# Routing chain of a fused attention and mixture-of-experts kernel, put in another order on its engines

## The chip, the cores and the metric

The kernel runs on one core of a Trainium2 chip. Times are device microseconds (us) of one execution; the time of a kernel is the median of its timed runs, and one further execution is profiled. The engines are TensorE (PE: matmuls and transposes; its weight loads are shown as PEld), VectorE (DVE), ScalarE (ACT), GpSimd (POOL) and SyncE (SP, which only issues DMAs here). Every engine works off its own program in order; they meet at semaphores.

## What is computed

```python
x = L0_attn_x                      # (4, 512, 128): 2048 tokens of 128 numbers
xn = _layernorm(x, axis=-1)
s = attention(xn)                  # causal, one head of 128, scores = (xn WQ')(xn WK')' * SCALE
# the feed-forward part, on the same xn:
#   xf  = xn * rsqrt(mean(xn**2) + 1e-6) * scale
#   ids = argmin over 8 centroids of  |xf|^2 + |c|^2 - 2 xf.c
#   a, g = split(xf @ up_w[id]);  y = (a * silu(g)) @ down_w[id]
g = silu(y + xn)
x = x + s * g
```

Each token goes to one expert of eight, that of the nearest centroid. `up_w` is 8 x 128 x 512, `down_w` 8 x 256 x 128, all in f32. `scale` holds 128 numbers, one for each feature.

## The kernel before, in words

The 2048 tokens are NT = 16 tiles of 128, in B = 4 batches of TB = 4 tiles. The work has four stages. The order on every engine is written out by hand, as the order of the calls at the end of each engine's block.

**First stage: normalise and project.** For each batch, DVE takes moments and normalises three tiles, ACT the fourth (`xn`, the right half of `rows_out`). PE transposes them, ACT copies the transposes to `xnT` (L391). `project_values` multiplies them by `wvc` = [values' weights, centroids] into a bank of `vd_banks`, and `project_norms` (L894) adds one more column there, |xn * scale|^2, from ACT's squares of the transposed tokens (`square_xT`, L401, tile `xs_sq`) and a column of ones. ACT copies the whole to `values` (L395, semaphore `values_ready`). PE makes `zT` for the scores from `xnT` and `qk` (`project_queries`, L877), and ACT copies it out (`copy_z`, L361), after a load of the table for Exp (L357). POOL multiplies the normalised tokens by the rms factor (L326, tile `xf`), as soon as DVE's reciprocal (L567, `stats_ready`) is there, and SP stores them batch by batch to `rows_dram` (L273).

**Second stage: the route.** It is a chain on DVE with two visits to PE. `choose_experts` (L575 to L595) makes distances, the minimum, and a one-hot of the expert (`onehot`, L594). PE's `rank_tokens` (L923, L924) counts with two matmuls; DVE's `place_tokens` (L601 on) turns the counts into every token's place in the order by expert, and builds one-hots of the place's lane (`hot_lane`, L598, 128 x 2048) and tile (`hot_tile`, `hot_val`). PE's `invert_order` (L930, 16 matmuls) turns them round, and `read_order` (L630) writes `token_of`. From then on POOL gathers the 16 tiles of rows by token (L334, it waits for `xf_stored` of all batches as well).

`link(instruction, meanwhile)` issues an instruction of the chain, then the work named `meanwhile`, and then waits for the first. The pair list (`list_runs`, `run_bounds`, `run_tile_bounds`, `count_tiles`, `count_pairs`, `sum_pairs`, `begin_pairs`, `shift_tiles`) and the first masks stand in such places. `list_pairs` and `place_pairs` finish the list: which tile meets which expert, PAIRS = 23 of them, read by PE and DVE into registers.

Beside the route runs attention for the score tiles 0 to 7 (EARLY = 8): `scores(n)` on PE (L945, L947), `mask_zeros(n)` (L706, tile `pen`) and `find_max(n)` (L715, tile `prob`, semaphore `masked_ready`) on DVE, `exponentiate` (L443) on ACT, `transpose_prob` (L957) on PE, `copy_probT` (L368) on ACT, `weigh_values` (L978) on PE. Tile n is (n mod 4 + 1) x 128 wide.

**Third stage: the pair loop.** For every pair PE does 8 passes of L1046 (up), a transpose of a gathered tile (L1017, in the first 14 steps) and 4 passes of L1065 (down), with ACT's Silu (L477) and DVE's products (L779, L798, L805) beside it. Step 0 needs `masked_ready` of tile 7, the numbers of the pairs and the first `up_cur`.

**Fourth stage:** scatter of the gates by POOL (L339), their load by SP (L278), attention of tiles 8 to 15, the products and the output.

The functions that the change touches, as they stand before:

Of the kernel before, what the change touches and what calls it, by code (L numbers as in the profile page):

```python
# [17 lines left out]
ALU = mybir.AluOpType  # L18
ACT = mybir.ActivationFunctionType
# [9 lines left out]
def build(nc, x_in, wq_in, wk_in, wv_in, scale_in, cent_in, up_in, down_in, out, xf_dram, gate_dram):  # L29
# [13 lines left out]
    VD = D + E + 1  # L43
    assert D == P and S == 512 and H2 == 512 and TB == 4
# [8 lines left out]
    with ExitStack() as ctx:  # L53
# [41 lines left out]
        xs_sq = sb("xs_sq", [P, 2, S])  # L95
# [15 lines left out]
        nx = sb("nx", [P, NT])  # L111
# [52 lines left out]
        xs_sq_ready = sem("xs_sq_ready")  # L164
# [123 lines left out]
        def _(pool):  # L288
# [32 lines left out]

            pool.wait_ge(stats_ready, 1)
# [30 lines left out]
        def _(act):  # L353
# [19 lines left out]
            act.dma_start(scale[:, :], scale_in.rearrange("(p a) -> p a", a=1)).then_inc(small_loaded, 16)  # L373
            act.wait_ge(zeroed, 7)
# [23 lines left out]
            def square_xT(b):  # L398
                if b >= 2:
                    act.wait_ge(values_psum, b - 1)  # L400
                a.activation(xs_sq[:, b % 2, :], xnT_bank[b][:, :], ACT.Square, bias=0.0, scale=scale[:, 0:1]  # L401
                             ).then_inc(xs_sq_ready, 1)
# [54 lines left out]
            copy_z(1)  # L457
# [36 lines left out]
        def _(dve):  # L494
# [71 lines left out]
            dve.wait_ge(root_ready, B + 1)  # L566
            v.reciprocal(rroot[:, 1, :], root[:, 1, :]).then_inc(stats_ready, 1)  # L567
# [6 lines left out]

            def choose_experts():  # L575
# [3 lines left out]
                link(v.tensor_tensor(rt["ny"][:, :, :], over_tiles(ny[:, :]), over_experts(root[:, 1, :]), ALU.mult))  # L579
                dve.wait_ge(consts_made, 11)  # L580
                dve.wait_ge(values_ready, B)
                v.tensor_tensor(nx[:, :], values[:, :, D + E], rroot[:, 1, :], ALU.mult)
# [4 lines left out]
                link(v.tensor_reduce(dmin[:, :], rt["dist"][:, :, :].rearrange("p e i -> p i e"), AX.X, ALU.min),  # L587
                     lambda: mask_zeros(0))
                link(v.tensor_tensor(nearest[:, :, :], rt["dist"][:, :, :], over_experts(dmin[:, :]), ALU.is_equal),
                     lambda: find_max(0))  # L590
# [6 lines left out]
            def hot_lanes():  # L597
                v.tensor_tensor(hot_lane[:, :, :], place_parts[:, 0, :].unsqueeze(1).broadcast_to([P, P, NT]),  # L598
                                lane_no[:, :, :], ALU.is_equal).then_inc(hot_ready, 1)

            def place_tokens():  # L601
# [7 lines left out]
                                     rank_ps, ALU.add), list_runs)  # L609
                link(v.tensor_tensor(rt["pick"][:, :, :], rt["full"][:, :, :], onehot[:, :, :], ALU.mult), run_bounds)  # L610
                with nc.allow_low_precision(reason="places are whole numbers below 2^24"):
                    link(v.tensor_reduce(place[:, :], rt["pick"][:, :, :].rearrange("p e i -> p i e"), AX.X, ALU.add),
                         run_tile_bounds)
                v.tensor_scalar(place_parts[:, 1, :], place[:, :], T - P, None, ALU.bitwise_and)
                link(v.tensor_scalar(place_parts[:, 0, :], place[:, :], P - 1, None, ALU.bitwise_and), count_tiles)
                hot_lanes()
# [225 lines left out]
        def _(pe):  # L842
# [91 lines left out]
            def scores(n):  # L934
# [4 lines left out]
                if n == 0:  # L939
                    pe.wait_ge(xnT_ready, B)  # L940
# [160 lines left out]
```

## Time and profile before

| | us |
|---|---|
| median of 3 runs | 99.81 (98.17 to 100.72) |
| profiled execution, its own time | 96.87 |
| its span, first to last instruction | 95.1 |
| PE busy | 79.3 (83%) |
| DVE busy | 65.7 (69%) |
| ACT busy | 50.2 (53%) |
| POOL busy | 49.0 (52%) |
| mean granted TensorE clock | 0.978 |

Busy time is a sum over the span; what it is worth to shorten a piece of work is read from the stage it lies in. The profiled execution is 2.94 us below the median of the timed runs.

### The profile page before, as it was taken

The numbers are of one execution on the slowest core, as the hardware profiler recorded it, in microseconds if no ns is written. First come the engines' busy times: TensorE is split into PE (matmuls) and PEld (weight loads), VectorE is DVE, ScalarE is ACT, GpSimd is POOL, SyncE is SP. The second block draws the span as 40 slices with busy tenths as digits, with TensorE's granted clock in tenths as the row PEclk, the third lists the DMA queues.
The fourth block names the chain that finished last, engine by engine and source line by source line (L and its number), as shares of the span: only waits on it lengthen the run. The fifth ranks groups of instructions, "written<-read, shape, count | busy, mean of one in ns | idle before, by whom it ended". The sixth has DMA issues, their size and how long they took to land.

```text
span 95.1 us, 2081 instructions
## 1 busy us (share of the span) xinstructions
PE 79.3 (83%) x612; PEld 68.9 (72%) x612; DVE 65.7 (69%) x236; ACT 50.2 (53%) x141; POOL 49.0 (52%) x77
## 2 busy tenths in 40 slices
PE   0897997907996999299999999999999897999700
PEld 0886996705353866199999999999999765778500
DVE  0499972044489899758768867759775679786970
ACT  2347798282407486596253444753444369777200
POOL 6990002991000087777778301777678775039900
PEclk9999999997599999999999999999999999999998
DMA  1972999999400013333333400012111111285356
GB/s 36 292 198 58 313 287 374 363 331 347 142 0 0 0 48 93 110 105 98 110 110 110 121 0 0 28 55 60 48 36 55 55 55 55 71 229 152 110 146 185
DMA packets 11914, 11.86 MB, mean 125 GB/s; under 512 B 1016, under 2 KB 9600, under 8 KB 11904
## 3 DMA queue, kind: packets, MB, share of 16 engines
q1 hardware_dynamic: 10464, 8.59, 29.2%
q0 software_dynamic: 1280, 3.15, 11.2%
q8 instruction: 5, 0.08, 0.4%
q14 instruction: 5, 0.04, 0.1%
q10 hardware_dynamic: 160, 0.00, 0.1%
HBM read 7.54 MB, written 4.19 MB: 123 GB/s over the span
## 4 chain that ended last, share of the span: by engine, by line
PE 50%; DVE 14%; ACT 10%; DMA 10%; issue 7%; POOL 3%; SPq 2%; DVEq 0%
PE banks L1046 22%; PE banks L1065 9%; PE banks L877 5%; DMA x<-in_L_attn_x_dram 4%; DMA gate_tok<-gate_dram 4%; PE banks L945 3%; POOL gate_dram L339 3%; PE banks L978 3%; DVE bn L521 3%; DMA gate_dram<-gate,token_of 2%; PE banks L894 2%; PE banks L957 2%; DVE rows_out L545 2%; DVE pen L706 2%; SPq L278 2%
## 5 line engine op out<-in xcount | busy, mean ns | idle before, releaser
L1046 PE MATMUL banks<-rowsT,up_cur 128*128 x184 | 24.4, 276 | 0.6 <-issue 0.6
L334 POOL DMA_INDIRECT rows<-rows_dram,token_of x16 | 15.6, 972 | 16.1 <-DVE token_of L630 11.5
L1046 PEld LDWEIGHTS banks<-rowsT,up_cur 128*128 128x128 f32 x184 | 22.4, 192 | 0.8 <-issue 0.8
L339 POOL DMA_INDIRECT gate_dram<-gate,token_of x16 | 15.9, 997 | 10.8 <-ACT gate L484 10.2
L477 ACT ACTIVATE silu_g<-banks 128x256 f32<-128x256 f32 x23 | 8.8, 383 | 16.3 <-PE banks L1046 16.3
L945 PE MATMUL banks<-xnT,zT 128*128 128x128 f32 (+3 forms) x32 | 12.3, 478 | 2.9 <-ACT zT L361 2.8
L1065 PE MATMUL banks<-down,hidT 128*128 x92 | 14.0, 277 | 0.3 <-DVE rows L805 0.3
L798 DVE TENSOR_TENSOR hidT<-banks,silu_g 128x256 f32<-128x256 f32 x23 | 9.7, 421 | 6.5 <-ACT silu_g L477 6.4
L779 DVE COPY up_cur<-up 128x512 f32 x23 | 10.1, 443 | 3.6 <-PE banks L1046 3.0
L1065 PEld LDWEIGHTS banks<-down,hidT 128*128 128x128 f32 x92 | 12.0, 192 | 0.5 <-issue 0.5
L978 PE MATMUL banks<-values,probT 128*128 128x128 f32 x80 | 11.8, 279 | 0.0
L978 PEld LDWEIGHTS banks<-values,probT 128*128 128x128 f32 x80 | 10.2, 192 | 0.7 <-ACT probT L368 0.7
L326 POOL TENSOR_SCALAR rows_out<-rows_out,rroot 128x128 f32<-128x128 f32 x16 | 5.8, 377 | 9.0 <-DVE rroot L567 9.0
L443 ACT ACTIVATE prob<-prob,neg_max 128x128 f32<-128x128 f32 (+3 forms) x16 | 8.9, 554 | 2.4 <-DVE neg_max L715 2.4
L957 PE MATMUL banks<-ident,prob 128*128 128x128 f32 x40 | 7.3, 281 | 2.6 <-ACT prob L443 2.0
L706 DVE TENSOR_SCALAR pen<-banks 128x128 f32<-128x128 f32 (+3 forms) x16 | 7.8, 486 | 1.9 <-PE banks L947 1.9
L368 ACT ACTIVATE probT<-banks 128x128 f32<-128x128 f32 (+3 forms) x16 | 6.9, 429 | 4.2 <-PE banks L957 4.2
L945 PEld LDWEIGHTS banks<-xnT,zT 128*128 128x128 f32 x32 | 5.3, 200 | 5.1 <-issue 4.4
L805 DVE SCALAR_TENSOR_TENSOR rows<-banks,pair_mask,rows 128x128 f32 x23 | 7.9, 343 | 0.8 <-PE banks L1065 0.5
L957 PEld LDWEIGHTS banks<-ident,prob 128*128 128x128 f32 x40 | 4.5, 141 | 5.3 <-ACT prob L443 3.5
L715 DVE CUSTOM_DVE_ANT_0 prob<-banks,pen 128x128 f32<-128x128 f32 (+3 forms) x16 | 7.8, 490 | 0.4
L849 PE MATMUL banks<-ident_bf 128*128 128x128 bf16 x40 | 3.9, 283 | 2.8 <-POOL causal L302 2.8
(133 smaller groups left out, 127.1 us busy)
## 6 DMA issues: line engine op xcount, KB each, us to landing
up<-in_L_ffn_up_w_dram SPq DMA_DIRECT2D x1, 2048.0 KB, 11.5
rows_dram<-rows_out SPq DMA_DIRECT2D x4, 512.0 KB, 4.3
x<-in_L_attn_x_dram SPq DMA_DIRECT2D x4, 256.0 KB, 3.7
gate_tok<-gate_dram SPq DMA_DIRECT2D x4, 256.0 KB, 3.8
out_dram<-gate_tok SPq DMA_DIRECT2D x3, 256.0 KB, 2.4
rows<-rows_dram,token_of POOLq DMA_INDIRECT x16, 2.8
gate_dram<-gate,token_of POOLq DMA_INDIRECT x16, 2.2
out_dram<-gate_tok SPq DMA_DIRECT2D x1, 192.0 KB, 2.6
```

The costliest lines, as they stand in the source:

```text
L334: g.indirect_dma_start(rows[:, t, :], None, rows_dram, bass.IndirectOffsetOnAxis(token_of[:, t:t + 1], 0)).then_inc(gathered[t], 16)
L339: g.indirect_dma_start(gate_dram, bass.IndirectOffsetOnAxis(token_of[:, t:t + 1], 0), gate[:, t, :], None).then_inc(scattered, 16)
L443: a.activation(prob[:, n % 4, 0:w], prob[:, n % 4, 0:w], ACT.Exp, bias=neg_max[:, n:n + 1], scale=-1.0, accum_out=row_sum[:, n:n + 1]).the ...
L477: a.activation(silu_g[:, t % 2, :, :], up_bank[t % 2][:, H:H2].rearrange("p (c i) -> p c i", c=HC), ACT.Silu).then_inc(silu_ready, 1)
L706: v.tensor_scalar(pen[:, n % 2, 0:w], score_bank[n % 3][:, 0:w], 0.0, MASKED, ALU.is_equal, ALU.mult).then_inc(pen_ready, 1)
L779: v.tensor_copy(up_cur[:, t % 3, :], up[:, bass.ds(up_starts[t], H2)]).then_inc(up_cur_ready, 1)
L798: v.tensor_tensor(hidT[:, t % 3, :, :], up_bank[t % 2][:, 0:H].rearrange("p (c i) -> p c i", c=HC), silu_g[:, t % 2, :, :], ALU.mult).then ...
L945: m.matmul(score_bank[n % 3][:, 0:w], zT[:, n * P:(n + 1) * P], xnT[:, b * S:b * S + w], start=True, stop=False)
L957: last = m.transpose(probT_bank[n % 2][:, j * P:(j + 1) * P], prob[:, n % 4, j * P:(j + 1) * P], ident[:, :])
L978: last = m.matmul(where, probT[:, b % 2, j, q * P:(q + 1) * P], values[:, b * TB + j, 0:D], start=(j == 0), stop=(j == q))
L1046: last = m.matmul(up_bank[t % 2][:, c * P:(c + 1) * P], up_cur[:, t % 3, c * P:(c + 1) * P], tile_at(rowsT, tiles[t]), start=True, stop=True)
L1065: last = m.matmul(down_bank[t % 2][:, 0:D], hidT[:, t % 3, c, :], down[:, bass.ds(down_starts[t] + c * D, D)], start=(c == 0), stop=(c == ...
```

## The change

DVE's and PE's hand-written orders around the route are rewritten, and the norm |xn * scale|^2 of the batches 2 and 3 is computed elsewhere.

- For batches 2 and 3 ACT's squares and PE's `project_norms` go. POOL multiplies these tokens by `scale_row`, a copy of `scale` on all partitions that a new DMA on ACT's queue loads, and DVE sums the squares tile by tile (`sum_squares`, eight times), four of them ahead of the rms reciprocal (`invert_rms`) and four behind.
- `normalise(3)`, the rms root and `copy_z(0)`, `copy_z(1)` come earlier on ACT; the Exp table is loaded after the two copies.
- On DVE no mask and no piece of the pair list stands inside the chain. One mask pair (tile 0) stands between `onehot` and `place_tokens`, one (tile 1) between the one-hots and `read_order`. The pair list follows in the gaps of the later masks.
- `hot_lane` is written in two halves, after `hot_val`; PE begins on the first.
- On PE both `project_queries(0)` and `(1)` come before the scores, the rank matmuls before `scores(2)`, and `invert_order` ahead of `scores(4)`.

```diff
+    ON_PE = 2
@@ POOL, ahead of the rms factor
+            pool.wait_ge(scale_row_loaded, 16)
+            for b in range(ON_PE, B):
+                pool.wait_ge(xn_ready, (b + 1) * ON_DVE)
+                pool.wait_ge(xn_ready_act, (b + 1) * (TB - ON_DVE))
+                g.tensor_tensor(xs[:, (b - ON_PE) * TB:(b - ON_PE + 1) * TB, :], xn[:, b * TB:(b + 1) * TB, :],
+                                scale_row[:, :].unsqueeze(1).broadcast_to([P, TB, D]), ALU.mult
+                                ).then_inc(xs_ready, 1)
@@ ACT
+            act.dma_start(scale_row[:, :], scale_in.rearrange("(a d) -> a d", a=1).broadcast_to([P, D])
+                          ).then_inc(scale_row_loaded, 16)
...
             square_xT(1)
+            normalise(3)
             copy_values(0)
-            normalise(3)
             copy_xT(2)
             copy_values(1)
+            act.wait_ge(ratio_ready, 1)
+            a.activation(root[:, 1, :], st["ratio"][:, :], ACT.Sqrt, bias=rms_eps[:, 0:1]).then_inc(root_ready, 1)
+            copy_xT(3)
             act.wait_ge(qk_psum, 1)
             a.activation(qk[:, :], bank[7][:, P:P + D], ACT.Copy).then_inc(qk_ready, 1)
-            copy_xT(3)
-            square_xT(2)
-            act.wait_ge(ratio_ready, 1)
-            a.activation(root[:, 1, :], st["ratio"][:, :], ACT.Sqrt, bias=rms_eps[:, 0:1]).then_inc(root_ready, 1)
-            square_xT(3)
             copy_values(2)
             copy_values(3)
+            copy_z(0)
+            copy_z(1)
             act.wait_ge(tables_loaded, 1)
             load_table(ACT.Exp)
-            copy_z(0)
@@ DVE
+            def sum_squares(i):
+                k = i - ON_PE * TB
+                dve.wait_ge(xs_ready, k // TB + 1)
+                if k >= 2:
+                    dve.wait_ge(norm_ready, k - 1)
+                v.tensor_tensor_reduce(xs_out[:, i % 2, :], xs[:, k, :], xs[:, k, :], 1.0, 0.0, ALU.mult, ALU.add,
+                                       norms[:, i:i + 1]).then_inc(norm_ready, 1)
...
             def hot_lanes():
-                v.tensor_tensor(hot_lane[:, :, :], place_parts[:, 0, :].unsqueeze(1).broadcast_to([P, P, NT]),
-                                lane_no[:, :, :], ALU.is_equal).then_inc(hot_ready, 1)
+                for half in (slice(0, NT // 2), slice(NT // 2, NT)):
+                    v.tensor_tensor(hot_lane[:, :, half],
+                                    place_parts[:, 0, half].unsqueeze(1).broadcast_to([P, P, NT // 2]),
+                                    lane_no[:, :, half], ALU.is_equal).then_inc(hot_ready, 1)
...
+            for i in range(ON_PE * TB, (ON_PE + 1) * TB):
+                sum_squares(i)
+            invert_rms()
+            for i in range((ON_PE + 1) * TB, NT):
+                sum_squares(i)
             choose_experts()
+            mask_zeros(0)
+            find_max(0)
+            place_tokens()
+            list_runs()
             mask_zeros(1)
+            run_bounds()
             find_max(1)
-            place_tokens()
+            run_tile_bounds()
+            read_order()
             mask_zeros(2)
+            count_tiles()
             find_max(2)
-            read_order()
+            count_pairs()
             mask_zeros(3)
+            sum_pairs()
             find_max(3)
-            attend(4, 0, EARLY)
+            begin_pairs()
+            mask_zeros(4)
+            shift_tiles()
+            find_max(4)
             list_pairs(5)
@@ PE
             project_values(2)
-            project_norms(2)
+            project_values(3)
             pe.wait_ge(qk_ready, 1)
             project_queries(0)
-            project_values(3)
-            project_norms(3)
+            project_queries(1)
...
             scores(0)
             scores(1)
-            project_queries(1)
+            rank_tokens()
             scores(2)
-            rank_tokens()
-            attend(3, 0, EARLY)
             project_queries(2)
             project_queries(3)
-            attend(4, 0, EARLY)
+            attend(3, 0, EARLY)
             invert_order()
-            for n in range(5, EARLY):
+            for n in range(4, EARLY):
                 attend(n, 0, EARLY)
```

PE's queue between the first projections and the rank matmuls, before (`vd_banks` and `zT` banks are both `banks`; the brackets name the semaphores):

```order
L877 MATMUL banks<-xnT,qk 128x512 [waits qk_ready]
L887 MATMUL banks<-wvc,xnT 128x136 [waits values_ready,xnT_ready]
L894 MATMUL banks<-ones,xs_sq 128x1 [waits xs_sq_ready]
L945 MATMUL banks<-xnT,zT 128x128 [waits zT_ready0,xnT_ready,consts_made]
L945 MATMUL banks<-xnT,zT 128x256
L877 MATMUL banks<-xnT,qk 128x512
L945 MATMUL banks<-xnT,zT 128x384 [waits values_ready]
L923 MATMUL banks<-onehot,not_before 128x128 [waits zT_ready1,onehot_ready]
L924 MATMUL banks<-onehot,ones_bf 128x128
```

and now, up to the matmuls that turn the order round:

```order
L914 MATMUL banks<-xnT,qk 128x512 [waits qk_ready]
L914 MATMUL banks<-xnT,qk 128x512
L982 MATMUL banks<-xnT,zT 128x128 [waits zT_ready0,consts_made]
L982 MATMUL banks<-xnT,zT 128x256
L961 MATMUL banks<-onehot,not_before 128x128 [waits zT_ready1,onehot_ready]
L982 MATMUL banks<-xnT,zT 128x384 [waits values_ready]
L914 MATMUL banks<-xnT,qk 128x512 [waits zT_ready0]
L914 MATMUL banks<-xnT,qk 128x512 [waits values_ready]
L982 MATMUL banks<-xnT,zT 128x512 [waits masked_ready]
L994 MATMUL banks<-ident,prob 128x128 [waits values_ready,prob_ready]
L969 MATMUL banks<-hot_val,hot_lane 128x32 [waits hot_ready]
L969 MATMUL banks<-hot_val,hot_lane 128x32 x7
```

The rank matmuls have moved ahead of one score tile and one projection, the norms' matmuls of two batches are gone, and the sixteen matmuls into the order wait twice, once for each half.

DVE's queue from `onehot` to `read_order`, now (all pieces of the pair list but `list_runs` to `run_tile_bounds` come behind it):

```order
L617 TENSOR_TENSOR onehot<-expert_no,amin 128x128 [waits chain_step]
L727 TENSOR_SCALAR pen<-banks 128x128 [waits score_psum]
L736 ISA prob,neg_max<-banks,pen 128x128 [waits pen_ready]
L631 SCALAR_TENSOR_TENSOR rt_base<-ones,banks 128x128 [waits rank_psum]
L642 TENSOR_TENSOR hot_val<-hot_tile,token_no 128x512 [waits chain_step]
L622 TENSOR_TENSOR hot_lane<-place_parts,lane_no 128x128x8 x2
L658 COPY run<-rt_base 128x8
L727 TENSOR_SCALAR pen<-banks 128x256 [waits score_psum]
L736 ISA prob,neg_max<-banks,pen 128x256 [waits pen_ready]
L667 TENSOR_SCALAR run_i<-run_i 128x16 [waits chain_step]
L651 TENSOR_REDUCE token_of<-banks 128x16 [waits order_psum]
L727 TENSOR_SCALAR pen<-banks 128x384 [waits masked_ready,score_psum]
```

The mask of tile 2 used to stand ahead of `token_of` and is now behind it; the mask of tile 0 has left the distances' chain.

## Rows read from the trace of the kernel before

**Rows 1.** Page, clock line: 40 slices of 2.4 us, granted TensorE clock in tenths.

```profile
PEclk9999999997599999999999999999999999999998
```

**Rows 2.** Chain that ended last, in time: start us, us, what.

```profile
40.45 1.15 PE banks L1046 x8
...
51.29 0.89 PE banks L1046 x8
...
52.29 0.45 PE banks L1065 x4
```

**Rows 3.** Waits of DVE, 13 to 41 us: total us, times, longest.

```profile
DVE nx L582 <- ACT values L395: 3.7, 1, 3.7
DVE rroot L567 <- ACT root L432: 1.8, 1, 1.8
DVE rt_base L606 <- PE banks L924: 1.7, 1, 1.7
DVE pen L706 <- PE banks L947: 1.3, 1, 1.3
```

**Rows 4.** Timeline of DVE: start us, us, line, operation, tiles, idle before.

```profile
13.69 0.18 DVE L565 TENSOR_TENSOR st_ratio<-moment,st_inv 128x16 f32<-128x16 f32 x1
...
20.54 0.33 DVE L586 TENSOR_TENSOR rt_dist<-rt_dot,nx 128x128 f32<-128x128 f32 x1
...
23.87 0.23 DVE L594 TENSOR_TENSOR onehot<-expert_no,amin 128x128 bf16<-128x128 bf16 x1
...
26.55 0.42 DVE L606 TENSOR_TENSOR_SCAN rt_base<-ones,banks 128x128 f32<-128x128 f32 x1 [1.65 <-PE banks L924]
...
28.43 1.23 DVE L598 TENSOR_TENSOR hot_lane<-place_parts,lane_no 128x2048 bf16<-128x2048 int16 x1
...
30.44 0.17 DVE L658 TENSOR_TENSOR pairs_start<-pairs_end,pairs_of 128x8 f32<-128x8 bf16 x1
...
30.73 0.55 DVE L706 TENSOR_SCALAR pen<-banks 128x384 f32<-128x384 f32 x1
...
32.21 0.19 DVE L630 TENSOR_REDUCE token_of<-banks 128x16 int32<-128x32 f32 x1 [0.33 <-PE banks L930]
32.31 0.68 DVE L706 TENSOR_SCALAR pen<-banks 128x512 f32<-128x512 f32 x1
...
33.96 0.29 DVE L715 CUSTOM_DVE_ANT_0 prob<-banks,pen 128x128 f32<-128x128 f32 x1
...
38.56 0.69 DVE L715 CUSTOM_DVE_ANT_0 prob<-banks,pen 128x512 f32<-128x512 f32 x1
```

**Rows 5.** Timeline of PE, the same columns.

```profile
16.41 1.10 PE L877 MATMUL banks<-xnT,qk 128*128 128x512 f32 x2
...
22.04 0.46 PE L945 MATMUL banks<-xnT,zT 128*128 128x128 f32 x2 [2.81 <-ACT zT L361]
...
23.08 2.02 PE L877 MATMUL banks<-xnT,qk 128*128 128x512 f32 x2
```

**Rows 6.** Timeline of ACT.

```profile
14.27 0.60 ACT L391 ACTIVATE xnT<-banks 128x512 f32<-128x512 f32 x1
...
19.26 0.63 ACT L395 ACTIVATE values<-banks 128x548 f32<-128x548 f32 x1 [2.05 <-PE banks L894]
19.91 1.28 ACT L357 ACT_TABLE_LOAD   x1
```

**Rows 7.** Timeline of POOL.

```profile
16.02 5.78 POOL L326 TENSOR_SCALAR rows_out<-rows_out,rroot 128x128 f32<-128x128 f32 x16 [9.02 <-DVE rroot L567]
33.30 1.17 POOL L334 DMA_INDIRECT rows<-rows_dram,token_of  x1 [11.50 <-DVE token_of L630]
```

**Rows 8.** POOL's product of 128 x 512, line L346: duration ns min/median/max.

```profile
L346 POOL TENSOR_TENSOR gate_tok<-attn,gate_tok x2: 1277/1430/1582, 84.7 to 87.3; 128x512 f32<-128x512 f32 x2
```

**Rows 9.** SP's stores of the rows, line L273, the last issued at 21.8 us.

```profile
L273 SPq DMA_DIRECT2D rows_dram<-rows_out x4: 360/372/595, 17.6 to 21.8; - x4
...
DMA to landing us min/median/max: 4.2/4.3/4.5
```

More of the change, by code:

```diff
@@ L110, in build @@
         centT_sq = sb("centT_sq", [P, E])
-        nx = sb("nx", [P, NT])
+        scale_row = sb("scale_row", [P, D])
+        xs = sb("xs", [P, NT - ON_PE * TB, D])
+        xs_out = sb("xs_out", [P, 2, D])
+        norms, nx = sb("norms", [P, NT]), sb("nx", [P, NT])
         rt = {n: sb("rt_" + n, [P, E, NT]) for n in
@@ L565, in _, with invert_rms @@
             v.tensor_tensor(st["ratio"][:, :], moment[:, :, 1], st["inv"][:, :], ALU.mult).then_inc(ratio_ready, 1)
-            dve.wait_ge(root_ready, B + 1)
-            v.reciprocal(rroot[:, 1, :], root[:, 1, :]).then_inc(stats_ready, 1)
+            def invert_rms():
+                dve.wait_ge(root_ready, B + 1)
+                v.reciprocal(rroot[:, 1, :], root[:, 1, :]).then_inc(stats_ready, 1)
             def over_tiles(ap):
@@ L579, in choose_experts @@
                 link(v.tensor_tensor(rt["ny"][:, :, :], over_tiles(ny[:, :]), over_experts(root[:, 1, :]), ALU.mult))
+                dve.wait_ge(values_ready, ON_PE)
+                v.tensor_copy(norms[:, 0:ON_PE * TB], values[:, 0:ON_PE * TB, D + E]).then_inc(norm_ready, 1)
+                dve.wait_ge(norm_ready, NT - ON_PE * TB + 1)
+                link(v.tensor_tensor(nx[:, :], norms[:, :], rroot[:, 1, :], ALU.mult))
                 dve.wait_ge(consts_made, 11)
                 dve.wait_ge(values_ready, B)
[L582 removed]
                 link(v.scalar_tensor_tensor(out=rt["dot"][:, :, :],
@@ L586, in choose_experts @@
                 link(v.tensor_tensor(rt["dist"][:, :, :], rt["dot"][:, :, :], over_experts(nx[:, :]), ALU.add))
[L587 to L590, printed above, removed]
+                link(v.tensor_reduce(dmin[:, :], rt["dist"][:, :, :].rearrange("p e i -> p i e"), AX.X, ALU.min))
+                link(v.tensor_tensor(nearest[:, :, :], rt["dist"][:, :, :], over_experts(dmin[:, :]), ALU.is_equal))
                 link(v.tensor_tensor(nearest_no[:, :, :], nearest[:, :, :], expert_no[:, :, :], ALU.mult))
@@ L886, in project_values @@
                     t = b * TB + i
-                    m.matmul(vd_banks[b % 2][:, i // 2, i % 2 * VD:i % 2 * VD + D + E], xnT[:, t * P:(t + 1) * P],
-                             wvc[:, 0:D + E], start=True, stop=True)
+                    last = m.matmul(vd_banks[b % 2][:, i // 2, i % 2 * VD:i % 2 * VD + D + E],
+                                    xnT[:, t * P:(t + 1) * P], wvc[:, 0:D + E], start=True, stop=True)
+                if b >= ON_PE:
+                    last.then_inc(values_psum, 1)
             def project_norms(b):
@@ L893, in project_norms @@
                 for i in range(TB):
-                    last = m.matmul(vd_banks[b % 2][:, i // 2, i % 2 * VD + D + E:(i % 2 + 1) * VD],
-                                    xs_sq[:, b % 2, i * P:(i + 1) * P], ones[:, 0:1], start=True, stop=True)
+                    last = m.matmul(vd_banks[b][:, i // 2, i % 2 * VD + D + E:(i % 2 + 1) * VD],
+                                    xs_sq[:, b, i * P:(i + 1) * P], ones[:, 0:1], start=True, stop=True)
                 last.then_inc(values_psum, 1)
```

31 lines of the change are left out of this document (12 added, 19 removed).

## The prediction

> **What bounds the kernel now.** I read the chain that ended last first. Its longest unbroken piece is the pair loop on PE: from 40.45 us on the steps stand back to back, and one lasts 52.29 + 0.45 - 51.29 = 1.45 us [rows 2]. The change touches nothing from there on. So 95.1 - 40.45 = 54.65 us of the span stay, and the question is when step 0 starts.
>
> Step 0 needs the numbers of the pairs, the mask of tile 7 and the first `up_cur`, all DVE's. That mask ends at 38.56 + 0.69 = 39.25 [rows 4], and step 0 follows 1.2 us later. So I go to the waits of DVE between 13 and 41 us [rows 3]. Four count: 3.7 us for `values` (the last of ACT's four copies), 1.8 us for the rms root, 1.7 us for the rank matmuls, 1.3 us for the first scores. Behind `token_of` at 32.21 it hardly waits. DVE sets the start of the loop through these 8.5 us of idleness; with 0.33 us before `token_of` [rows 4] it is 8.8 us. What is cut out of them comes forward one for one, less what DVE gets to do in addition.
>
> Where the waits come from: `values` of batch 3 was copied at 19.26, having waited 2.05 us for PE [rows 6]. The first score waited 2.81 us for `zT` [rows 5], which stood behind that copy and a 1.28 us table load [rows 6]. After that pause the clock fell: the page grants full speed except in the slices from 22.8 to 26.4 us or so [rows 1], and one `project_queries` took 2.02 us there against 1.10 before [rows 5], the level of 1.2 GHz against that of 2.4. The rank matmuls came in this stretch, behind that projection and a score tile.
>
> **The change, part by part.** Each time is of this profiled execution.
>
> *Norms.* DVE is through with `st_ratio` at 13.87 [rows 4]. It then does eight `sum_squares` of 128 x 128. No such instruction is in this trace; the nearest is `find_max` of 128 columns, 0.29 us [rows 4]. With the reading of its sum I take 0.3 each, 2.4 in all (0.2 to 0.45 each: 1.6 to 3.6). POOL's products are 128 x 512; one took 1.28 to 1.58 [rows 8]. POOL is idle for 9.02 us there [rows 7]; the first can start when batch 2 is normalised, 12.1, and the two end at 12.1 + 2 x 1.43 = 15.0. So the first four sums run to 15.1, the reciprocal of the rms to 15.4, the last four to 16.6. POOL starts `xf` then, 0.5 us earlier than at 16.02 [rows 7].
>
> *Distances.* They need the last `values`. ACT copied the last `xnT` at 14.27 [rows 6] and does so at about 14.5 now, ahead of `qk` and without two squares. PE's projection of batch 3 follows at once, to 16.2, and `values` is there at 16.9. DVE comes to it at 17.3 (product with `ny`, copy of 8 norms, `nx`: 0.7). So this wait of 3.7 is gone, and so is that for the root. From `rt_dist` at 20.54 to the end of `onehot` at 23.87 + 0.23 = 24.10 it was 3.56 [rows 4], less the wait of 1.3 [rows 3] and 0.3 of mask work between: 2.0, and `rt_dot` ahead of it 0.4. So `onehot` is ready at 17.3 + 2.4 = 19.7 instead of 24.10. **4.4 us earlier.**
>
> *Ranks.* The two projections of queries end at 18.0 on PE, their copies on ACT at 17.9 and 18.7 (the table load behind them hits only Exp, which is first wanted at 20.3), the two scores at 18.95. The rank matmuls wait for `onehot` and are done at 20.0. In between DVE does the mask of tile 0, 0.6 us, to 20.25. The wait of 1.65 has become useful work.
>
> *Places.* From `rt_base` to `hot_lane` took 28.43 - 26.55 = 1.88 [rows 4] with pieces of the list between; I take 1.75, then `hot_tile` and `hot_val`, 0.65. `hot_lane` whole is 1.23 [rows 4]; a half costs between 0.6 (nothing lost) and 1.2 (nothing saved by halving). I take 0.65, since the inner run stays contiguous. Halves ready at 23.3 and 23.95. PE has scores 2 and 3 and two projections ahead, at full clock 0.9 + 1.9 + 1.1 (rows 5 have 1.10 for one projection, 0.97 of it before the next may start), so it is free at 23.8, and the order is ready at 24.9. DVE fills that with the mask of tile 1 (0.8) and pieces of the list (0.35) and reads the order at 25.1: `token_of` at 25.3 instead of 32.40, **7.1 us earlier**.
>
> *What has only been put off.* Behind `token_of` DVE now has the mask of tile 2 as well, 32.21 - 30.73 less the idle 0.33, 1.15 us [rows 4], and five pieces of the list of 0.17 each [rows 4], half hidden in the masks' own latency: 0.4. From there to the end of mask 7 it is 39.25 - 32.31 = 6.95, as before. Sum: 25.3 + 1.15 + 0.4 + 6.95 = 33.8, against 39.25. **Step 0 comes 5.4 us earlier**, at 35.0. Cross-check by idleness: 8.8 go; 2.4 (sums) + 0.25 (copy of norms, second half) + 0.35 (pieces no longer hidden) + 0.4 (idleness I leave) come in; 5.4 again.
>
> *Queues moved past.* The gathers wait for `token_of` and for the stores of all rows. The last store was issued at 21.8 and landed 4.3 to 4.5 later [rows 9], 26.2 at most. That is now the later of the two: it becomes the bound where `token_of` was. POOL took 0.9 us from `token_of` to the first gather (33.30 - 32.40, rows 7 and 4), so gathers start at 27.1, 6.2 us earlier, more than the loop's 5.4. They are no new bound. The `scale_row` DMA sits on ACT's queue before anything is wanted there; I cost it at nothing, and at 0.3 us if it delays `x`.
>
> **The sum.** 96.87 - 5.4 = 91.5 for an execution like the profiled one. That lies 2.94 below the median of the runs, so for the median 99.81 - 5.4 = **94.4 us**. The sum's own bounds: sums 0.8 cheaper or 1.2 dearer, halves up to 1.1 dearer, the pieces 0.4 either way, `x` 0.3: mostly 93.5 to 96.
>
> **Rivals.** *DVE and POOL hinder each other.* DVE's sums now run beside POOL's products and `xf`. The trace has one such meeting: `rt_dist` beside `xf` took 0.33 [rows 4], hardly more than the 0.29 of another 128 columns [rows 4], so I cost it at nothing. But if each waits for the other to end, the first sum stands until POOL's second product ends (15.0, 1.1 lost), and the last four each wait for an `xf` instruction of 5.78/16 = 0.36 [rows 7], near 1 us in all: 2.1 lost, 96.5 us. The Trainium skill has this as a rule: SBUF — State Buffer, section "SBUF: two separate sides", says that an instruction of VectorE with two inputs in SBUF and one of GpSimd that reads SBUF exclude each other for their whole length. By that rule the forecast would be this rival's 96.5; the row of `rt_dist` doesn't show it.
>
> *The masks' round trips.* Behind `token_of` the masks 3 to 7 need scores that need masks two tiles back, with Exp and transposes between on PE's queue. PE's work up to the transposes of the rows ends at about 32, DVE's list at 32.6: 0.6 us of slack. An Exp of 0.7 to 0.9 in series three times takes 2.2, 1.6 of it seen: 96.0 us.
>
> *It doesn't arrive.* The later stages could hold an end that doesn't move (a transfer, the gathers). Against it: everything behind step 0 hangs on the loop, and the loop on nothing earlier. 98.8 us if four fifths of it are lost.
>
> *Slower: TensorE's clock.* Before, it fell to 1.2 GHz after a pause of 2.81 us and gave half speed for some 3 us. The pauses I expect now are 0.8 us (before the ranks) and about 1.5 (register loads ahead of step 0, as before), so it should stay up. Should it be down when the loop starts, each step costs 1.45 us more; from four steps on (5.8 us) the kernel is slower than before, and six steps give 99.81 - 5.4 + 8.7 = 103.1 us. The Trainium skill, TensorE: Matmul & The Clock Gate, section "What's actually happening", says that the throttled state is the default and that activity releases it; the recovery inside dense work in these rows agrees.
>
> *More than forecast:* sums at 0.2 and no exposed list pieces, 93.2 us.
>
> **Chances.** Forecast 0.58; hindrance 0.15; round trips 0.12; more 0.06; doesn't arrive 0.05; clock 0.04. Range 92.7 to 97.4: it takes in the forecast, both rivals near it and the larger gain, and leaves out the last two and the far ends of the others. Faster by over 2% (below 97.8; 2% is about what a measurement of this kernel can tell): 0.87, the first four with a little taken off for their ends. Within 2%: 0.08. Slower: 0.05.
>
> **What would show it.** In the profile after: `onehot` at 19.7, `token_of` at 25.3, step 0 at 35.0, no long wait of DVE on `values`, the clock line without its dip near 23 us, the first gather near 27. Sums of squares over 0.45 us each speak for the hindrance; waits of DVE's `pen` for scores behind 26 us for the round trips. The prediction is wrong if step 0 comes forward by less than 4 us, or if 54.65 us behind it doesn't hold.

## The result: 3.0 us faster, a little over half of the forecast, and the profile after

| | before | changed |
|---|---|---|
| median | 98.01 us (96.23 to 100.72, 10 runs) | 94.97 us (93.05 to 96.50, 10 runs) |
| profiled execution, own time | 96.87 | 98.89 |
| its span | 95.1 | 97.1 |
| its mean granted TensorE clock | 0.978 | 0.916 |

The ratio is 0.963, with a 95% interval of 0.953 to 0.973. Ratios in this document compare only the fast runs of both kernels, those within 1.5% of the kernel's fastest, while medians are over all timed runs. The forecast was 94.4 us, inside 92.7 to 97.4. But it stood against a median of 99.81, from three runs; ten give 98.01. So the change brought 3.0 us and not 5.4. The right time came partly from a base that was 1.8 us too high.

The first profile of the changed kernel is a peculiar execution. Its clock line, from the page (40 slices, tenths of full speed), against [rows 1]:

```profile
PEclk9998555558999999999999999999999999999995
```

The level of 1.2 GHz lasts from the fourth slice to the tenth, about 9.5 to 22.6 us. Its DVE timeline at the start (start us, us, line, operation, tiles, idle before and releaser):

```profile
3.70 0.87 DVE L532 BATCH_NORM_STATS2 bn<-x 128x6 f32<-128x128 f32 x4 [3.70 <-DMA x<-in_L_attn_x_dram]
...
6.28 0.87 DVE L532 BATCH_NORM_STATS2 bn<-x 128x6 f32<-128x128 f32 x4 [1.29 <-DMA x<-in_L_attn_x_dram]
```

Batch 2 of `x` came 1.3 us later than before, and PE, busy to 6.1 us, had little work until 8.26. The clock was low for most of the first stage, and DVE still waited 2.15 us for `values` here (to 24.15 us), behind projections at that clock. I had the changed kernel profiled again, in the first experiment; that trace is what the steps of the forecast are compared with.

### The profile page after: what moved, and what is told of

Its sections match the earlier page's. It is cut to its first block, busy times and chain, and to the rows that moved or that the text cites. A ratio compares the mean times of both kernels' runs of the same rounds, so it can differ in the third digit from the quotient of the medians.

```text
span 97.1 us, 2077 instructions
## 1 busy us (share of the span) xinstructions
PE 82.7 (85%) x596; PEld 72.7 (75%) x596; DVE 69.9 (72%) x254; ACT 49.5 (51%) x139; POOL 52.0 (54%) x79
## 4 chain that ended last, share of the span: by engine, by line
PE 56%; DVE 14%; DMA 12%; issue 5%; ACT 3%; POOL 3%; SPq 1%; DVEq 0%
PE banks L1081 21%; PE banks L1100 9%; PE banks L924 8%; DMA x<-in_L_attn_x_dram 5%; DMA gate_tok<-gate_dram 5%; PE banks L905 4%; PE banks L1015 4%; PE banks L933 3%; POOL gate_dram L352 3%; PE banks L994 3%; DMA gate_dram<-gate,token_of 2%; PE banks L982 2%; PE banks L1054 2%; DVE gate_tok L866 1%; ACT prob L455 1%
## 5 line engine op out<-in xcount | busy, mean ns | idle before, releaser
L982 PE MATMUL banks<-xnT,zT 128*128 128x128 f32 (+3 forms) x32 | 11.6, 453 | 0.2 <-DVE neg_max L736 0.2
L924 PE MATMUL banks<-wvc,xnT 128*128 128x136 f32 x32 | 7.7, 425 | 0.5 <-ACT xnT L406 0.5
L924 PEld LDWEIGHTS banks<-wvc,xnT 128*128 128x128 f32 x32 | 7.2, 322 | 0.6 <-ACT xnT L406 0.6
```

Source lines behind the costliest of these rows:

```text
L924: last = m.matmul(vd_banks[b % 2][:, i // 2, i % 2 * VD:i % 2 * VD + D + E], xnT[:, t * P:(t + 1) * P], wvc[:, 0:D + E], start=True, stop= ...
L982: m.matmul(score_bank[n % 3][:, 0:w], zT[:, n * P:(n + 1) * P], xnT[:, b * S:b * S + w], start=True, stop=False)
```

## The experiments

Four kernels at a time ran on one chip, each group beside the kernel before: its medians were 97.72, 98.08 and 98.44 us in the three groups. So each median is best read against its own group's. "Low-clock executions" are those whose mean granted clock is under 0.98. The mean is a rough sign only: it takes in the end of an execution, where TensorE has nothing left to do, and executions at 0.98 and more differ too.

**1. The changed kernel again** (no edit).

> The changed kernel once more, for a second trace. In its first trace the load of x's second batch landed at 6.26 us instead of 4.94, TensorE had almost nothing to do between 6.5 and 8.3 us, and its granted clock was at the 1.2 GHz level from about 9.5 to 22.6 us. Theory A (the scale_row load, 128 rows of 512 bytes on ACT's queue, delays x): x's second batch lands at 6.1 to 6.4 again, whatever the clock does. Theory B (that load cost nothing, the late x was this execution's own): it lands at 4.9 to 5.1. Time 93 to 95.5 us, 3 to 4 us below the kernel before.

94.71 us (before 97.72; ratio 0.961, 0.951 to 0.970). Waits of DVE between 3 and 42 us (total us, times, longest), to hold against [rows 3]:

```profile
DVE bn L532 <- DMA x<-in_L_attn_x_dram: 3.6, 1, 3.6
DVE hidT L835 <- ACT silu_g L488: 2.4, 2, 1.9
DVE up_cur L816 <- issue: 0.6, 1, 0.6
DVE norms L594 <- issue: 0.2, 1, 0.2
```

All four waits of [rows 3] are gone, as forecast. DVE's timeline, with the columns of [rows 4]:

```profile
12.32 1.70 DVE L556 TENSOR_SCALAR rows_out<-x,rroot,st_shift 128x128 f32<-128x128 f32 x3
...
14.43 0.97 DVE L576 TENSOR_TENSOR st_ratio<-moment,st_inv 128x16 f32<-128x16 f32 x1
15.33 0.28 DVE L594 CUSTOM_DVE_ANT_0 xs_out<-xs 128x128 f32<-128x128 f32 x1
...
18.51 0.44 DVE L608 SCALAR_TENSOR_TENSOR rt_dot<-values,rt_ny 128x128 f32<-128x128 f32 x1
...
20.81 0.25 DVE L617 TENSOR_TENSOR onehot<-expert_no,amin 128x128 bf16<-128x128 bf16 x1
...
21.52 0.41 DVE L631 TENSOR_TENSOR_SCAN rt_base<-ones,banks 128x128 f32<-128x128 f32 x1
...
23.97 1.28 DVE L622 TENSOR_TENSOR hot_lane<-place_parts,lane_no 128x1024 bf16<-128x1024 int16 x2
...
26.22 0.18 DVE L651 TENSOR_REDUCE token_of<-banks 128x16 int32<-128x32 f32 x1
...
33.80 0.69 DVE L736 CUSTOM_DVE_ANT_0 prob<-banks,pen 128x512 f32<-128x512 f32 x1
```

And POOL beside it; below it DVE's last three normalisations in the trace before:

```profile
12.15 1.28 POOL L331 TENSOR_TENSOR xs<-rows_out,scale_row 128x512 f32<-128x512 f32 x1 [5.06 <-DVE rows_out L556]
14.10 1.27 POOL L331 TENSOR_TENSOR xs<-rows_out,scale_row 128x512 f32<-128x512 f32 x1 [0.67 <-DVE rows_out L556]
16.96 6.21 POOL L339 TENSOR_SCALAR rows_out<-rows_out,rroot 128x128 f32<-128x128 f32 x16 [1.58 <-DVE rroot L580]
28.47 1.18 POOL L347 DMA_INDIRECT rows<-rows_dram,token_of  x1 [5.30 <-DMA rows_dram<-rows_out]
```

```profile
12.43 0.86 DVE L545 TENSOR_SCALAR rows_out<-x,rroot,st_shift 128x128 f32<-128x128 f32 x3
```

Read the two together. `st_ratio` took 0.18 us before [rows 4]; now it takes 0.97 and ends at 15.40. POOL's product ends at 15.37. The three normalisations begun beside the first product take 1.70 (0.86 in the trace before) though the work is the same.

TensorE's clock, in stretches of a microsecond (busy us, instructions, granted clock, share of DMA, GB/s), and the first steps of the loop, with the third step before below them:

```profile
35.00:36.00 1.00, 0.36 (x3) 1.00 0.47 131
36.00:37.00 1.00, 1.00 (x9) 0.69 0.36 90
37.00:38.00 1.00, 1.00 (x6) 0.50 0.26 78
38.00:39.00 1.00, 1.00 (x7) 0.50 0.29 102
39.00:40.00 1.00, 1.00 (x8) 0.61 0.45 131
40.00:41.00 1.00, 1.00 (x12) 1.00 0.50 131
```

```profile
35.69 1.47 PE L1081 MATMUL banks<-rowsT,up_cur 128*128 x8 [0.64 <-issue]
...
38.66 1.60 PE L1081 MATMUL banks<-rowsT,up_cur 128*128 x8
...
41.31 1.06 PE L1081 MATMUL banks<-rowsT,up_cur 128*128 x8
```

```profile
44.43 1.06 PE L1046 MATMUL banks<-rowsT,up_cur 128*128 x8
```

Step 0 comes 4.76 us earlier than in [rows 2]. But the first two steps take 41.31 - 35.69 = 5.62 us; before they took 3.98 (40.45 to 44.43). 1.64 us go back right behind step 0, at the low clock. As to the load, theory A's prediction fell: batch 2 of `x` was not late here (DVE did not wait for it). The longest of the four loads took 5.2 us against 4.0 before. The third number of these rows is that load, in experiment 1 and in the trace before:

```profile
DMA to landing us min/median/max: 2.8/4.2/5.2
DMA to landing us min/median/max: 2.8/3.7/4.0
```

Over all fourteen traces the longest load of `x` took 5.1 to 5.5 us in the seven with the early `scale_row` load, and 3.9 to 4.8 in the seven without it or with it late. So the early load does lengthen a load of `x` each time, but only in the first trace was batch 2 the late one.

**2. The load of `scale_row` later.**

```diff
-            act.dma_start(scale_row[:, :], ...).then_inc(scale_row_loaded, 16)
+            sp.dma_start(scale_row[:, :], ...).then_inc(scale_row_loaded, 16)   # SP, behind wait_ge(qk_loaded, 32)
```

> The changed kernel with the scale_row load moved to SP's queue, behind the wait for the query and key weights, where x has landed. Theory A: x's second batch lands at 4.9 again, the first stage is 1.3 us earlier, the early pause of TensorE is short, and the time is 1.3 to 2.0 us below the changed kernel, near 92 us and 5.4 us below the kernel before. Theory B: the same time as the changed kernel within 0.3 us.

93.20 us, 1.5 below the changed kernel in the same group. The trace shows nothing earlier behind the first stage, though (its longest load of `x` took 4.3 us): `onehot` starts at 20.78 (20.81), step 0 at 35.87 (35.69). What differs is the share of low-clock executions, 1 of 6 against 4 of 7, too few to prove much. The other five took 92.98 to 93.65 us, the changed kernel's other three 92.95 to 93.34: like for like there is no gain. So the 1.5 us are of the size that theory A gave, but its mechanism is not what this trace shows, and chance in the share of low clocks is not ruled out.

**3. The kernel before, with that load added.**

```diff
+            act.dma_start(scale_row[:, :], scale_in.rearrange("(a d) -> a d", a=1).broadcast_to([P, D])
+                          ).then_inc(scale_row_loaded, 16)
```

> The kernel before with nothing added but the scale_row load at the place where the change has it (POOL waits for it at 16 us, long after it has landed). Theory A: x's second batch lands 1.3 us later and the kernel is 1.0 to 2.0 us slower than before. Theory B: no difference above 0.3 us.

98.62 us against 97.72, ratio 1.013 (1.004 to 1.021). That is 0.9 us by the medians, between the two theories' ranges. It leans to theory A, but all six executions (97.39 to 99.60) lie within those of the kernel before in the same group (96.60 to 100.49), so the size is not settled. In the trace batch 2 of `x` is in time and `onehot` starts at 23.85 (23.87); the longest load of `x` took 5.1 us. Step 0 comes at 40.72 (40.45), and its clock line is worse than [rows 1]:

```profile
PEclk9999999996699859999999999999999999999995
```

The second low stretch lies at about 32.8 to 36.1 us, behind an idle 0.90 us of TensorE. It is the likely place of the 0.27 us that step 0 is later. That this trace's clock fell twice does not show that the load made it fall.

**4. TensorE kept busy longer ahead of the first transposes.**

```diff
-            keep_busy(1, bank[7])
+            keep_busy(2, bank[7])
```

> The changed kernel with the loop that keeps TensorE busy ahead of the first transposes run twice instead of once, so that TensorE works to about 8.3 us through the wait for x. It leaves x late. If the low clock of the first trace comes from that pause, the executions with a mean granted clock under 0.98 go away and the median falls by 1 to 1.5 us, to about that of the changed kernel's executions at high clock (93.3). If the clock has nothing to do with this pause, median and spread stay as they are.

93.50 us, 1.2 below, as expected; of 6 executions 1 is low-clock. Step 0 at 35.77. With experiment 2 it says that much of the changed kernel's median is a matter of how often the clock falls. Whether these two edits make it fall less often is not shown: 2 of 12 executions against 11 of the changed kernel's 20 (seven of thirteen in the result, four of seven in experiment 1), and neither edit touches the pause where it fell in experiment 1.

**5. POOL's products tile by tile.**

```diff
-                g.tensor_tensor(xs[...4 tiles...], xn[...], scale_row[...], ALU.mult).then_inc(xs_ready, 1)
+                for i in range(b * TB, (b + 1) * TB):
+                    g.tensor_tensor(xs[:, i - ON_PE * TB, :], xn[:, i, :], scale_row[:, :], ALU.mult).then_inc(xs_ready, 1)
```

> The changed kernel with POOL's two products of 128 x 512 cut into eight of 128 x 128. In the second trace of the changed kernel a DVE instruction issued beside one of these products ended only when the product did: st_ratio took 0.97 us instead of 0.18, three normalisations took 1.70 instead of 0.86. Theory A (the two engines exclude each other for a whole instruction): a piece blocks DVE for 0.4 us at most, st_ratio falls below 0.6 us, the first sum of squares starts 0.5 us or more ahead of 15.33, token_of and step 0 come 0.3 to 0.8 us earlier. Theory B (DVE is slowed by the amount POOL moves, not held): the first sum starts at 15.3 as before, since POOL moves as much.

93.76 us (before 98.08; ratio 0.947, 0.942 to 0.953). DVE's timeline:

```profile
12.45 1.21 DVE L556 TENSOR_SCALAR rows_out<-x,rroot,st_shift 128x128 f32<-128x128 f32 x3
13.58 0.44 DVE L574 TENSOR_SCALAR st_rad<-moment 128x16 f32<-128x16 f32 x1
...
14.34 0.51 DVE L576 TENSOR_TENSOR st_ratio<-moment,st_inv 128x16 f32<-128x16 f32 x1
14.78 0.61 DVE L594 CUSTOM_DVE_ANT_0 xs_out<-xs 128x128 f32<-128x128 f32 x1
...
16.03 0.08 DVE L594 DVE_READ_ACCUMULATOR2_ANT norms<- 128x1 f32 x1
```

The longest hold is now the length of one short product, 0.3 to 0.4 us, where it was 0.8 and more. So the engine that started first has its way for a whole instruction: theory A. But there are more instructions to collide with: the first two sums take 0.61 and 0.53. Together only 0.2 us come out: `token_of` at 25.99 (26.22), step 0 at 35.52 (35.69), under the 0.3 to 0.8 expected. But this execution's last three normalisations also began 0.13 us later (12.45 against 12.32); counted from them, `token_of` is 0.36 us nearer.

**6. The new order alone, the norms of all batches on TensorE.** No `scale_row`, `xs`, `sum_squares`; `square_xT(2)`, `square_xT(3)`, `project_norms(2)`, `project_norms(3)` put back:

```diff
             project_values(2)
+            project_norms(2)
             project_values(3)
+            project_norms(3)
...
             copy_xT(3)
+            square_xT(2)
+            square_xT(3)
             act.wait_ge(qk_psum, 1)
```

> The new order alone: norms of all four batches on ACT and TensorE as in the kernel before (no scale_row load, no product on POOL, no sum of squares on DVE), and the new order on DVE, ACT and TensorE otherwise. Theory A (the order brings most): the distances start about 1 us later than 18.51, step 0 comes 3.5 to 4.2 us ahead of the kernel before, and the time is 1 us above the changed kernel's at most. Theory B (taking the norms off TensorE is what brings it): step 0 comes less than 2.5 us ahead, the time is 2 us or more above the changed kernel's.

95.47 us (before 98.08; ratio 0.971, 0.964 to 0.979). Step 0 at 36.66, 3.8 us ahead of the kernel before and 0.97 behind the whole change. Theory A: the order brings most, the norms about 1 us at step 0. (Five of these six executions are low-clock; the sixth took 93.00 us, no more than the changed kernel's 92.95 to 93.34 at high clock.) The rows that tell the order's worth, DVE's and PE's first of the loop:

```profile
21.79 0.23 DVE L595 TENSOR_TENSOR onehot<-expert_no,amin 128x128 bf16<-128x128 bf16 x1
...
27.17 0.18 DVE L629 TENSOR_REDUCE token_of<-banks 128x16 int32<-128x32 f32 x1
```

```profile
36.66 1.16 PE L1055 MATMUL banks<-rowsT,up_cur 128*128 x8 [0.64 <-issue]
```

Here `st_ratio` took 0.17: no product on POOL, no hold.

**7. `hot_lane` undivided.**

```diff
-                for half in (slice(0, NT // 2), slice(NT // 2, NT)):
-                    v.tensor_tensor(hot_lane[:, :, half], ...).then_inc(hot_ready, 1)
+                v.tensor_tensor(hot_lane[:, :, :], ...).then_inc(hot_ready, 1)
```

> The changed kernel with hot_lane undivided. By the second trace TensorE began to invert the order at 24.80 us, after the first half; undivided it can begin at 25.3. If the halves do what they should, token_of comes 0.3 to 0.5 us later and step 0 as much. If DVE's mask of tile 1 and the pieces behind it are what token_of waits for (DVE came to it without idling), token_of and step 0 stay within 0.15 us and the halves brought nothing.

93.55 us, four executions between 93.42 and 93.73, all with a clock of 0.98 or more, so its median can't be set against one half of whose executions are lower. Against the changed kernel's three at high clock in experiment 1 (92.95 to 93.34) they are some 0.3 us longer. The trace says the same. From `hot_lane` to `token_of` it is 26.81 - 24.24 = 2.57 us, against 26.22 - 23.97 = 2.25 with halves, and DVE waits for PE again:

```profile
26.81 0.19 DVE L649 TENSOR_REDUCE token_of<-banks 128x16 int32<-128x32 f32 x1 [0.29 <-PE banks L967]
```

The halves are worth 0.3 us.

**8. TensorE's pause ahead of step 0 filled.**

```diff
                 transpose_row(t)
+            keep_busy(2, bank[4])
             load_pairs(0)
```

> The changed kernel with 16 matmuls of 128 columns that nobody reads, in TensorE's pause ahead of step 0 (33.2 to 34.4 us in the second trace, where the granted clock then fell to the 1.2 GHz level from 36.2 to 39.6 us and the first three steps took 5.6 us instead of 4.0). If that pause is what lets the clock fall, the executions with a mean granted clock of 0.97 become few, and the median falls by about 1 us to 93.5. If the falls come from elsewhere, the share of such executions (7 of 13 and 4 of 7 so far) stays.

93.04 us (before 98.08; ratio 0.949, 0.944 to 0.955). Five of six executions have a clock of 0.987 or more, one 0.976, the profiled one. Its clock line shows the low level only at the end, where TensorE has finished:

```profile
PEclk9999999999999999999999999999999999999955
```

Step 0 comes at 35.95, no earlier than in the first experiment. From executions at 0.966 to 0.974, which were half of the changed kernel's, none is left; nor is there one in the other three kernels with this fill (experiments 9, 11 and 12), so none in 24 executions. So with the pause ahead of the loop filled the clock no longer falls there, and the fall costs about 1.6 us (93.25 against 94.87 us, the medians of experiment 1's executions above and below 0.98). The pause alone does not decide it: in the traces of experiments 2, 4, 5 and 7 and of the kernel before it is as long, and the clock stays up.

**9. Load late, products by tile, pause filled** (the diffs of 2, 5 and 8 together).

> The changed kernel with three edits together: the scale_row load late on SP's queue, POOL's products tile by tile, and the 16 unread matmuls ahead of step 0. If the three gains are of their own (less waiting of DVE for POOL 0.2 us, no late x, no low clock at step 0), the median is 92.3 to 92.8, below each of the single edits (93.2, 93.8, 93.0). If load and fill cure the same thing (the clock), it is 93.0.

92.56 us (91.96 to 92.94), before 98.44: the fastest kernel of the study, 5.9 us below by the medians (ratio 0.961, 0.953 to 0.969, which rests on only two executions of the kernel before, 95.92 and 96.72). It is within the 92.3 to 92.8 of gains that are of their own. Step 0 at 35.23. In this trace `st_ratio` met none of POOL's products; the three normalisations took 1.24 us and the first three sums 0.53 to 0.55 apiece, held as in experiment 5:

```profile
14.23 0.17 DVE L576 TENSOR_TENSOR st_ratio<-moment,st_inv 128x16 f32<-128x16 f32 x1
14.32 0.55 DVE L594 CUSTOM_DVE_ANT_0 xs_out<-xs 128x128 f32<-128x128 f32 x1
```

**10. The kernel before, with its pause filled.** I put unread matmuls where PE waits 2.81 us in [rows 5], and left all else alone.

```diff
             pe.wait_ge(consts_made, 2)
+            keep_busy(4, bank[1])
             scores(0)
```

> The kernel before with 32 unread matmuls of 128 columns in TensorE's pause ahead of the first scores (19.3 to 22.0 us), and nothing else. Theory A (a good part of what the change brings is that this pause no longer lets the clock fall): the dip near 23 us goes, the rank matmuls come 1 us or more earlier, and the median falls by 1.0 to 1.8 us, to 96.3 to 97. Theory B (the dip lies in the shade of DVE's own waits): it falls by less than 0.5 us.

95.71 us (95.16 to 96.26) against 98.44 (95.92 to 101.40). Here the medians and the ratio must be told apart. The fall of 2.7 us is more than the 1.0 to 1.8 expected. The ratio is 0.993 (0.983 to 1.003), no difference: against the two fastest executions of the kernel before (95.92 us at 0.988, 96.72 at 0.963) the fill gives nothing sure. What it does is that all executions are now like that: six clocks from 0.986 to 0.994, where the eleven of the kernel before lie between 0.938 and 0.988. TensorE's timeline, against [rows 5], and three rows of DVE and PE behind it:

```profile
19.05 1.95 PE L849 MATMUL banks<-ident_bf 128*128 128x128 bf16 x32
22.00 0.46 PE L945 MATMUL banks<-xnT,zT 128*128 128x128 f32 x2 [1.00 <-ACT zT L361]
...
22.89 1.08 PE L877 MATMUL banks<-xnT,qk 128*128 128x512 f32 x2
...
24.75 0.22 PE L923 MATMUL banks<-onehot,not_before 128*128 128x128 bf16 x1
```

```profile
25.06 0.42 DVE L606 TENSOR_TENSOR_SCAN rt_base<-ones,banks 128x128 f32<-128x128 f32 x1 [0.19 <-PE banks L924]
...
30.73 0.19 DVE L630 TENSOR_REDUCE token_of<-banks 128x16 int32<-128x32 f32 x1 [0.34 <-PE banks L930]
```

```profile
38.98 1.15 PE L1047 MATMUL banks<-rowsT,up_cur 128*128 x8 [0.64 <-issue]
```

The projection takes 1.08 us instead of 2.02, DVE starts on the ranks at 25.06 instead of 26.55, `token_of` at 30.73 instead of 32.21, step 0 at 38.98 instead of 40.45: 1.47 us from the clock alone. Theory A. The rest of the 2.7 us no pair of traces shows; in most executions of the kernel before the clock is lower than in its one trace (0.978), and experiment 3's trace, at 0.954, has a second fall.

**11. The new order alone, with the pause ahead of step 0 filled** (6 and 8 together).

> The new order alone (norms of all batches on TensorE, as in the sixth experiment), with the 16 unread matmuls ahead of step 0, to hold the clock alike. In traces step 0 came at 36.66 with the order alone and at 35.69 with the whole change. If the norms' part is worth that difference, the median is 0.7 to 1.2 us above the filled changed kernel's 93.0, so 93.7 to 94.2; if the norms' load and products give it back (late x, DVE held by POOL), it is 93.0 to 93.4.

93.43 us, between the two expectations. The whole change with the same fill had 93.04 in the group before, where the kernel before was 0.36 faster. So with the clock held, the norms' part is worth 0.4 us by the medians as they are, and nothing (0.03) if the two groups' kernels before are set equal: less than the 0.97 by which its step 0 is earlier. Two of the six executions took 94.34 and 94.79 us at clocks of 0.984 and 0.982, so the clock is not all that scatters.

**12. Load late and pause filled** (2 and 8 together).

> The changed kernel with the late scale_row load and the 16 unread matmuls, POOL's products as they are. Against the filled changed kernel (93.0) it shows what the early load costs when the clock is held: 0.2 us or less if that load hurts only through the pause and the clock, 0.5 us or more if it delays x in most executions.

92.80 us, 0.24 below the filled kernel with the early load (0.6, if the groups' kernels before are set equal). Small, between the two expectations. Beside the order alone in the same group (93.43, experiment 11) it is 0.63 us faster: that is the norms' part with the load out of the way. Held beside experiment 2's 1.5 us it suggests that most of what the early load costs, it costs through the clock; with six executions a kernel that is not shown.

## Why the prediction was right and where it was off

**Which waits go: right.** The four of [rows 3] went and nothing of the kind came in their place, but for the 2.15 us for `values` in the first, low-clock trace. In experiment 1 DVE has no wait for another engine between the first load and the loop. DVE set the start of step 0 before and does so now.

**Distances: the step that failed first.** I had costed "Norms" as if DVE and POOL did not meet, the hindrance at nothing. The first sum started at 15.33 instead of 13.87, `rt_dot` at 18.51 (forecast: ready for it at 17.3), and `onehot` was ready at 21.06 instead of 19.7. That is the rival of mutual hindrance, to which I gave 0.15; it was the case. I had set it aside on one row, `rt_dist` with 0.33 us. That row lay beside POOL instructions of 0.36 us, and tells little of products four times as long. The rule of the Trainium skill (SBUF — State Buffer, "SBUF: two separate sides") spoke against the change, and the trace agrees where the products are concerned: DVE's 0.97 us end with POOL's product. The rival's second half did not happen: the last four sums ran beside `xf` at 0.2 to 0.4 us apiece, though each reads two inputs in SBUF. There the measurement departs from the rule. (`xf` took 6.21 us against 5.78, so part of the meeting may have fallen on POOL; no run separates that.) So 1.4 us were lost, and not 2.1. My sign for the hindrance, sums of over 0.45 us, looked at the wrong instructions: it was the three normalisations and `st_ratio` that were held. The eight sums themselves, 2.4 by the forecast, took 2.3 with the reciprocal among them.

**Ranks, places: right in their lengths.** From `onehot`'s end to `rt_base` 0.5 us (0.55 forecast), the two halves 1.28 (1.3), `token_of` at 26.22 instead of 25.1, that is the 1.3 us carried on, with 0.2 got back. Behind it 0.4 us more were got back: from `token_of` to the end of tile 7's mask it took 8.1 us instead of 8.5, since the pieces of the list, 0.4 by the forecast, hid almost wholly. The mask of tile 7 ended at 34.49 (33.8), step 0 came at 35.69 (35.0), 4.76 us earlier where 5.4 were forecast. The gathers became bound by the row stores, as the text said; at 28.47 and not 27.1, since `xf` had waited too. The loop did not wait for them.

**"54.65 us of the span stay": wrong, and the larger part.** Behind step 0 it is 93.0 - 35.69 = 57.3 us in experiment 1. That it should hold was one of my two conditions for being right; this trace breaks it. 1.64 of the 2.7 are the low clock in the first steps. I had seen the pause ahead of step 0 ("about 1.5", as before) and concluded that the clock should stay up. By the mean clocks it falls in half of the executions; one trace, experiment 1's, shows the place. So the clock rival, to which I gave 0.04 and 5.8 us or more, did come, but at 1.6 us. The remainder is the tail: over all fourteen traces the stretch behind step 0 lies between 54.4 and 57.3, and between 54.4 and 55.9 in all but experiment 1's. The load of the gates takes 3.3 to 4.9 us and DVE's product after it 0.6 to 1.7, once more beside POOL's (4.6 and 1.3 in experiment 1, 3.6 and 0.85 in the trace before). With 54.65 the profiled execution of the kernel before was near the short end of that, so most other executions look worse behind step 0.

**The clock: the mechanism was named, its weight was not.** I wrote that the fall before the ranks goes, which it does, and counted it inside the chain. I did not ask what share of the kernel before's *median* hangs on it. Experiment 10 gives it: 1.47 us of step 0, 2.7 us of the median. So nearly as much as the whole change brings (3.0 us) can be had with one line in the old kernel; what the change brings beyond that is seen only with the clock held on both sides. There, in one group, 95.71 (old order) stands against 93.43 (new order) and 92.80 (new order and norms, load late): 2.3 us for the order and 0.6 for the norms. With the early load, as the change has it, the norms bring 0.4 at most.

**The base: wrong.** I took 99.81 from three runs between 98.17 and 100.72 and added 2.94 to an execution like the profiled one. Ten runs have a median of 98.01, 1.1 over the profiled execution. What is left of the forecast is its sum for an execution like the profiled one, 96.87 - 5.4 = 91.5. Add 0.7 for the later step 0 and 2.7 for the stretch behind it, and it is 94.9, where experiment 1's execution took 94.71. For the median, the same sum from the right base gives 98.01 - 5.4 = 92.6, which is 2.4 us under what was measured. That the forecast of 94.4 lies near 94.97 is in good part luck: the base was 1.8 us too high where the saving was 2.4 us too large.

**Open.** Whether the early load of `scale_row` raises the number of low-clock executions, and how. It lengthens one load of `x` by about 1 us in every trace, and batch 2 came 1.3 us late in the first. Why a pause of the same length lets the clock fall in some executions and not in others is open too, and so is why one execution took 96.50 us, the slowest timed one of the changed kernel, at a clock of 0.99. That the 128 rows of `scale_row` come from one address may be the reason for the longer loads; it was not tried.

## What to carry to other kernels

A row of short instructions says nothing about whether two engines hinder each other when one of them issues long ones: look for an instruction that ends together with the other engine's, and try cutting long POOL instructions that lie beside DVE's chain (here worth 0.2 to 0.4 us). When a kernel's runs scatter, list the granted clock of each run before pricing anything: a pause on TensorE ahead of dense work may cost more in the median than in the one trace at hand, and unread matmuls in the pause test it with one line. And when two parts of a change can be had apart, time the one-line part alone in the old kernel first.

## What the runs showed of the hardware that I had not expected

- An instruction of POOL can hold one of DVE up until it ends: `st_ratio` 0.18 to 0.97 us beside a product of 1.27; 0.51 beside products of a quarter of the size.
- After a pause of TensorE of some 2.5 us with only 0.8 us of work in it (33.2 to 35.7) the clock was at the 1.2 GHz level from about 36.4 to 39.6 us, inside dense work. Mean clocks like that execution's came in about half of the executions of one and the same kernel, and with 16 more matmuls of 128 columns in the pause in none of 24.
- A load of 64 KB on another queue, which nobody waits for early on, went with a longer load of `x`: the longest took 5.1 to 5.5 us in seven traces with it, 3.9 to 4.8 in seven without. What that costs the kernel is less sure (0.9 us by the medians of experiment 3, 0.2 to 0.6 in experiment 12).
